# 72 unread matmuls ahead of TensorE's first work, in a fused attention and mixture-of-experts kernel

## Chip, cores and metric

The kernel runs on one core of a Trainium2 chip. The metric is the device time of one execution, in microseconds (us). The kernel before took 678.16 us (median of 3 runs, 677.88 to 678.31).

## The reference

One transformer block on 8 sequences of 512 tokens with 128 features. The first half is attention with 8 heads that share one key and one value head, the second a layer of 9 experts of which each token uses two.

```python
x = x + attn(layernorm(x))
#   q = x@Wq + bq + pe (8 heads of 128); k, v = split(x@Wkv + bkv); k = k + pe
#   softmax(causal(q @ k.T / sqrt(128))) @ v, heads joined, @ Wo
x = x + moe(layernorm(x))
#   top 2 of 9 experts by softmax(x@Wr), their weights scaled to sum 1
#   out = sum over the two: w_e * (silu(x@Wg[e]) * (x@Wu[e])) @ Wd[e]
```

## The kernel before, in words

All five engines have programs of their own, written out by hand in order; they meet at semaphores. SyncE (SP) starts the loads from memory. First comes `x` of sequence 0, then the constants, `wkv`, its bias and the positions (semaphore `ld_kv`), `wq` and its bias (`ld_q`), `wo`, `wr` and a table (`ld_o`), then the rest of `x` and the experts' weights.

**The start.** VectorE (DVE) takes the moments of sequence 0 (L975 to L982), GpSimd (POOL) raises the variance to the power -1/2 (L377), VectorE writes the normed rows `xn` (L989). TensorE (PE) waits for `ld_kv` and for `xn`, transposes `xn` (`project_x`, L514) and a part of `wkv` (L691), multiplies for the keys (`project_k`; the three matmuls of `pairs` are L499, L500 and L503, since each float32 product is a sum of three products of rounded parts), for head 0's queries, for the joined value and output weights (`value_weights`, L639) and for head 1's queries. Between these ScalarE (ACT) rounds (L806, L899, L810, L830), VectorE adds biases and takes the remainders of the rounding (L995, L1242, L1000, L1005, L1016), and POOL takes the remainder of the queries (L399). The first scores that need POOL's remainder are L499 to L503 with `kT` and `qT`; VectorE masks them at L1028.

**The attention.** `body(b, ...)` is one sequence; its eight steps `s` are the heads, and TensorE works on the scores of head `s` and on transposes (L575) and products with the values (L589, L594) of the head before. Sequence 0 is written out, sequences 1 to 6 are a loop `Fori(1, B - 2, 2)` of two bodies each, so it is passed three times and jumps back twice; sequence 7 is written out again. POOL's indirect DMAs (L388) send the rows to their experts' places in memory.

**The experts.** 72 tiles of 128 rows in 9 groups: groups 0 and 1 written out, a loop over six, and the last one written out. Rows come from memory (L725 transposes them), are multiplied (L499 to L503, L740, L751) and go back by indirect DMA (L474). In the end VectorE adds both results of each token to `x`, and SyncE stores it.

**What the change touches.** TensorE's program just ahead of `pe.wait_ge(ld_kv, LD_KV)`; VectorE's just ahead of `dve.wait_ge(ld_x0, 16)`; and `dve.memset(one_bf)` (L1252), which stood behind head 0's queries. `one_bf` is a 128 x 128 bfloat16 tile of ones, read before the change only by `ranks` (L630, L633) in sequence 1 and later. `o_bank` is PSUM bank 5, into which TensorE's L691 writes next, with start=True. The built program of TensorE has 4,436 instructions of 64 bytes (a weight load and a matmul for each product, waits, and registers). Counted from 0, its attention loop begins at 713 and its branch back is number 2256; the experts' loop begins at 3712 and its branch back is number 4054.

Of the kernel before, what the change touches and what calls it, by code (L numbers as in the profile page):

```python
# [111 lines left out]
def block_kernel(nc, x, wq, bq, wkv, bkv, wo, wr, wg, wu, wd, consts, dest, positions, out):  # L112
    ctx = ExitStack()
    with ctx:
        def sb(name, shape, dt=F32):
            return ctx.enter_context(nc.sbuf_tensor(name, shape, dt))

        def sem(name):
            return ctx.enter_context(nc.semaphore(name))
# [22 lines left out]
        one_bf = sb("one_bf", [128, 128], BF16)  # L142
# [96 lines left out]
        o_bank = bank[5]  # L239
# [10 lines left out]

        ld_x0 = sem("ld_x0"); ld_x = sem("ld_x"); ld_kv = sem("ld_kv"); ld_q = sem("ld_q")
        ld_o = sem("ld_o"); ld_moe = sem("ld_moe"); pool_pow = sem("pool_pow"); pool_e2 = sem("pool_e2")
        pe_wvT = sem("pe_wvT"); act_wvT = sem("act_wvT"); pool_wsum = sem("pool_wsum")
        pe_wvo = sem("pe_wvo"); pe_bvo = sem("pe_bvo")
# [238 lines left out]
        def _(pe):  # L495
# [12 lines left out]
            def project_x(b, first):  # L508

                pe.wait_ge(dve_xn, b + 1)  # L510
                if not first:
                    pe.wait_ge(dve_lg, b - 1)
                for t in range(QT):
                    last = pe.transpose(b_bank[:, t * 128:(t + 1) * 128], xn[:, t, :], ident)  # L514
                last.then_inc(pe_xnT, 1)
# [23 lines left out]
            def queries(b, h):  # L539

                if h == 0:
                    pe.wait_ge(dve_kT, b + 1)
                elif h == 3:
                    pe.wait_ge(dve_vw, 4 * b + 3)
                else:
                    pe.wait_ge(dve_q, 8 * b + h)
                pairs(a_bank[:, :], cols(wq_sb, h * D, (h + 1) * D), cols(xnT, 0, T)).then_inc(pe_q, 1)
# [98 lines left out]
            def body(b, first, last, odd):  # L646
# [3 lines left out]
                for s in range(H):  # L650
# [35 lines left out]
                    if s >= H - 2 and not last:  # L686
                        queries(b + 1, s - (H - 2))

            pe.wait_ge(ld_kv, LD_KV)
            project_x(0, True)  # L690
            pe.transpose(o_bank[:, 0:D], wkv_in[:, D:2 * D], ident).then_inc(pe_wvT, 1)  # L691
# [265 lines left out]
        def _(dve):  # L957
# [12 lines left out]
            def moments(b, which, st_, mv_):  # L970

                if not isinstance(b, int):
                    passed(dve)
                for t in range(QT):
                    ins = dve.bn_stats(st_[:, t, :], x_tile(b, t))  # L975
                link(ins)
                if not isinstance(b, int):
                    passed(dve)
                for t in range(QT):
                    ins = dve.bn_aggr(mv_[:, t, :], st_[:, t, :])  # L980
                link(ins)
                dve.tensor_scalar(veps[:, which, :], mv_[:, :, 1], EPS, None, ALU.add).then_inc(dve_var[which], 1)  # L982
# [201 lines left out]
            def body(b, first, last, odd):  # L1184
# [48 lines left out]
                            place(b - 1)  # L1233
                assert first or last or count["n"] - at == STEPS

            dve.wait_ge(ld_x0, 16)
            moments(0, 0, stats, mv)
            norm_in(0)
# [10 lines left out]
            dve.wait_ge(ld_o, LD_O)  # L1249

            dve.tensor_copy(lt_bf[:, :], cst[:, C_LT:C_LT + 128])
            dve.memset(one_bf[:, :], 1.0)  # L1252
            dve.tensor_copy(fill[:, :], cst[:, C_CAP:C_CAP + E])
            link(dve.tensor_copy(payload[:, :, :, D].bitcast(I32),
                                 dst0[:, 0:SCATTERS].rearrange("p (t k) -> p t k", k=TOPK)))
# [107 lines left out]
```

## Time and profile before

| | |
|---|---|
| median of 3 runs | 678.16 us |
| lowest, highest | 677.88, 678.31 us |
| profiled execution, span from first to last instruction | 676.8 us |
| median less that span | 1.36 us |
| mean granted TensorE clock | 0.975 |
| TensorE busy | 616.0 us, 91% |
| VectorE busy | 513.7 us, 76% |
| ScalarE, GpSimd busy | 391.4 us, 262.6 us |

The profile is one execution; of it the span is given, and the time of the same execution as the runs are timed is not listed apart. Starts are counted from the span's start. A row of the timeline gives start, duration, engine, line, operation, output and inputs, shape and count, and in brackets how long the engine had been idle and for whom. "issue" is idle time for which the profile shows no releaser. A matmul's duration includes its way through the array, so the rate at which matmuls follow is read from their starts. The granted clock is a share of 2.4 GHz: 1.00 is 2.4 and 0.50 is 1.2 GHz.

### The profile page before, as it was taken

Reading aid. Unit: us, or ns where it says so; the run is one execution under the profiler, and the core shown is the slowest. Engines: PE = TensorE matmul, PEld = TensorE weight load, DVE = VectorE, ACT = ScalarE, POOL = GpSimd, SP = SyncE. Lnnn points to the kernel's source line nnn. Section 1 sums busy time; section 2 is a strip of 40 time slices with the busy share of each in tenths; the row PEclk is TensorE's granted clock in tenths of the full one; section 3 lists DMA queues with packets and bytes.
Section 4 is the critical chain, followed back from the end, with each engine's and each line's share of the span. In section 5 each row is a group of like instructions: output and inputs, shape, how many; then the busy total and the mean of one; then the engine's idle time right before and its main releaser. Section 6 shows DMA issues by size and latency. Waiting matters only on the chain.

```text
span 676.8 us, 14140 instructions
## 1 busy us (share of the span) xinstructions
PE 616.0 (91%) x4031; PEld 544.6 (80%) x4032; DVE 513.7 (76%) x1703; ACT 391.4 (58%) x1127; POOL 262.6 (39%) x246
## 2 busy tenths in 40 slices
PE   3999999999989999996999999999997999999930
PEld 2788789888868988885888888888897999999930
DVE  5788788979868897884889798899678555656625
ACT  2577577756747775673676677676743444444410
POOL 4665332252163226124321621622445644444420
PEclk9999999999999999997999999999999999999985
DMA  9225000000010000000000000001113222222239
GB/s 263 64 64 150 23 1 1 10 25 0 2 33 0 0 8 24 0 3 24 13 1 1 32 1 1 29 5 32 33 44 96 75 63 63 56 59 66 59 115 282
DMA packets 42019, 30.91 MB, mean 46 GB/s; under 512 B 4992, under 2 KB 39392, under 8 KB 41952
## 3 DMA queue, kind: packets, MB, share of 16 engines
q1 hardware_dynamic: 37600, 21.16, 12.1%
q0 software_dynamic: 4352, 8.99, 3.9%
q8 instruction: 26, 0.43, 0.3%
q14 instruction: 41, 0.34, 0.2%
HBM read 17.93 MB, written 12.21 MB: 45 GB/s over the span
## 4 chain that ended last, share of the span: by engine, by line
PE 56%; issue 17%; DVE 10%; POOL 7%; DMA 3%; SPq 3%; ACT 3%; POOLq 0%; DVEq 0%
PE bank L499 9%; PE bank L503 9%; PE bank L500 9%; PE bank L575 6%; PE bank L751 6%; PE bank L589 5%; PE bank L594 4%; POOL qT L399 4%; PE bank L740 3%; DVE pr L1041 3%; POOL xs_dram L388 2%; SPq L363 2%; DVE pr L1028 1%; PE bank L725 1%; PE bank L556 1%
## 5 line engine op out<-in xcount | busy, mean ns | idle before, releaser
L399 POOL TENSOR_TENSOR qT<-qT_in,qT 128x512 fp32r<-128x512 f32 x64 | 84.8, 1326 | 216.7 <-ACT qT L830 215.1
L835 ACT ACTIVATE pr<-pr,nmax 128x128 f32<-128x128 f32 (+3 forms) x256 | 142.5, 559 | 39.0 <-DVE nmax L1028 36.9
L1028 DVE CUSTOM_DVE_ANT_0 pr<-bank,cst 128x128 f32<-128x128 f32 (+3 forms) x256 | 117.3, 489 | 48.2 <-PE bank L503 43.9
L843 ACT COPY pT<-bank 128x128 f32<-128x128 f32 (+3 forms) x256 | 105.4, 422 | 83.7 <-PE bank L575 81.2
L575 PE MATMUL bank<-cst,pr 128*128 128x128 f32 x640 | 104.6, 276 | 5.8 <-issue 5.5
L1041 DVE TENSOR_SCALAR pr<-pr,rinv 128x128 f32<-128x128 f32 (+3 forms) x256 | 102.2, 444 | 2.5 <-DVE rinv L1037 0.3
L474 POOL DMA_INDIRECT y_dram<-pr,wgu_in x72 | 69.1, 960 | 78.9 <-ACT pr L927 75.0
L589 PE MATMUL bank<-pT,vw 128*128 128x384 f32 (+2 forms) x384 | 95.1, 384 | 0.0
L575 PEld LDWEIGHTS bank<-cst,pr 128*128 128x128 f32 x640 | 79.1, 141 | 19.4 <-issue 8.9
L589 PEld LDWEIGHTS bank<-pT,vw 128*128 128x128 f32 x384 | 71.4, 190 | 24.3 <-issue 0.3
L499 PE MATMUL bank<-kT,qT 128*128 128x256 f32 (+2 forms) x192 | 81.5, 424 | 0.7 <-POOL qT L399 0.3
L388 POOL DMA_INDIRECT xs_dram<-payload,slot x64 | 62.7, 979 | 37.2 <-DVE slot L1112 20.7
L594 PE MATMUL bank<-pT,vw 128*128 128x128 f32 x512 | 69.5, 279 | 7.1 <-ACT pT L843 7.1
L927 ACT ACTIVATE pr<-bank,wgu_in 128x128 f32<-128x128 f32 x72 | 26.5, 368 | 77.4 <-PE bank L751 77.4
L594 PEld LDWEIGHTS bank<-pT,vw 128*128 128x128 f32 x512 | 62.2, 192 | 10.5 <-ACT pT L843 10.5
L503 PE MATMUL bank<-kT,qT 128*128 128x256 f32 (+2 forms) x192 | 65.6, 342 | 0.0
L500 PE MATMUL bank<-kT,qT 128*128 128x256 f32 (+2 forms) x192 | 65.0, 339 | 0.0
L751 PE MATMUL bank<-wd_sb,pT 128*128 x432 | 60.8, 278 | 0.6 <-ACT pr L927 0.6
L1274 DVE TENSOR_TENSOR pT<-pT,bank 128x352 f32<-128x352 f32 x72 | 37.4, 520 | 24.9 <-ACT pT L921 18.8
L751 PEld LDWEIGHTS bank<-wd_sb,pT 128*128 128x128 f32 x432 | 54.5, 194 | 0.8 <-issue 0.8
L499 PE MATMUL bank<-wgu_sb,xsT 128*128 x144 | 53.8, 373 | 1.5 <-issue 1.5
L835 ACT ACTIVATION_READ_ACCUMULATOR pr<-pr,nmax 128x1 f32 x256 | 48.8, 191 | 0.0
(152 smaller groups left out, 1229.5 us busy)
## 6 DMA issues: line engine op xcount, KB each, us to landing
wgu_in<-xs_dram SPq DMA_DIRECT2D x72, 65.0 KB, 1.9
x_all<-L_attn_x SPq DMA_DIRECT2D x8, 256.0 KB, 4.3
pT<-y_dram SPq DMA_DIRECT2D x8, 256.0 KB, 4.7
vw<-y_dram SPq DMA_DIRECT2D x8, 256.0 KB, 5.4
out<-x_all SPq DMA_DIRECT2D x8, 256.0 KB, 4.1
wgu_in<-L_ffn_Wg SPq DMA_DIRECT2D x9, 176.0 KB, 2.3
wgu_in<-L_ffn_Wu SPq DMA_DIRECT2D x9, 176.0 KB, 2.4
wd_sb<-L_ffn_Wd SPq DMA_DIRECT2D x2, 576.0 KB, 6.6
```

The source lines that it names most:

```text
L399: pool.tensor_tensor(qT[1][:, h % 2, :], qT_in[:, h % 2, :], qT[0][:, h % 2, :].bitcast(F32), ALU.subtract).then_inc(pool_ql, 1)
L499: pe.matmul(out, w[0], x[0], start=True, stop=False)
L500: pe.matmul(out, w[1], x[0], start=False, stop=False)
L503: return pe.matmul(out, w[0], x[1], start=False, stop=True)
L575: last = pe.transpose(t_bank[qt % 2][:, kt * 128:(kt + 1) * 128], pr[:, h % 2, PR[qt] + kt * 128:PR[qt] + (kt + 1) * 128], ident)
L589: pe.matmul(o_bank[:, kt * 128:q3], vw[:, kt, h * D:(h + 1) * D], pT[:, h % 2, kt, kt * 128:q3], start=(h == 0 and kt == 0), stop=False)
L594: last = pe.matmul(o_bank[:, q3:], vw[:, kt, h * D:(h + 1) * D], pT[:, h % 2, kt, q3:], start=False, stop=(h == H - 1 and kt == QT - 1))
L751: last = pe.matmul(bank[7][:, 0:D], hidT[:, i % 2, c * 128:(c + 1) * 128], wd_flat[:, bass.ds(e * (IC * D) + c * D, D)], start=(c == 0), s ...
L835: act.activation(p, p, ACT.Exp, bias=nmax[:, h % 2, qt:qt + 1], scale=-1.0, accum_out=rsum[:, h % 2, qt:qt + 1]).then_inc(act_p, 1)
L843: act.copy(pT[:, h % 2, 0:qt + 1, qt * 128:(qt + 1) * 128], t_bank[qt % 2][:, 0:(qt + 1) * 128].rearrange("p (k q) -> p k q", q=128)).then ...
L1028: dve.tensor_tensor_reduce(out=pr[:, h % 2, PR[qt]:PR[qt + 1]], in0=s_bank[qt], in1=cst[:, C_MASK + T - w:C_MASK + T], scale=-SCALE, scala ...
L1041: dve.tensor_scalar(p, p, rinv[:, h % 2, qt:qt + 1], None, ALU.mult).then_inc(dve_pn, 1)
```

## The change

VectorE writes the ones first of all, before it waits for `x`, and raises a new semaphore. TensorE waits for it and multiplies the ones by themselves 72 times, 128 x 128 by 128 x 128 in bfloat16, each with start=True into the first 128 columns of `o_bank`. Nothing reads that result. Then both engines go on as before. The built program of TensorE has 4,580 instructions, 144 more: 72 weight loads and 72 matmuls, instructions 16 to 159. Its attention loop begins at 857 with the branch back at 2400, its experts' loop at 3856 with the branch back at 4198.

```diff
@@ TensorE
+            pe.wait_ge(dve_one, 1)
+            for _ in range(72):
+                pe.matmul(o_bank[:, 0:128], one_bf[:, :], one_bf[:, :], start=True, stop=True)
             pe.wait_ge(ld_kv, LD_KV)
             project_x(0, True)
             pe.transpose(o_bank[:, 0:D], wkv_in[:, D:2 * D], ident).then_inc(pe_wvT, 1)
@@ VectorE
+            dve.memset(one_bf[:, :], 1.0).then_inc(dve_one, 1)
             dve.wait_ge(ld_x0, 16)
             moments(0, 0, stats, mv)
             norm_in(0)
@@ VectorE, behind queries(0, 0)
             dve.tensor_copy(lt_bf[:, :], cst[:, C_LT:C_LT + 128])
-            dve.memset(one_bf[:, :], 1.0)
             dve.tensor_copy(fill[:, :], cst[:, C_CAP:C_CAP + E])
```

The order of TensorE's instructions at the start of its program, as a difference between the two (`one_bf` is the tile of ones, `cst` holds the identity, `bank` any PSUM bank):

```order
 L494 UNCONDITIONAL_BRANCH
+L692 MATMUL bank<-one_bf 128x128 x72
 L514 MATMUL bank<-cst,xn 128x128 x4
-L691 MATMUL bank<-cst,pT 128x128
+L695 MATMUL bank<-cst,pT 128x128
 L499 MATMUL bank<-xnT,wk_sb 128x512
```

One row of 72 is new; the rest stands as before, with lines of the source moved by four.

VectorE's program from its start, of the changed kernel:

```order
L960 UNCONDITIONAL_BRANCH
L1240 MEMSET one_bf 128x128
L979 BN_STATS stats<-x_all 128x6 x4
L984 BN_AGGR mv<-stats 128x2 x4
L986 TENSOR_SCALAR veps<-mv 128x4
L993 TENSOR_SCALAR xn<-x_all,mv,rstd 128x128 x4
```

The memset has moved here from its place between the copies of `lt_bf` and `fill`.

## Rows read from the trace of the kernel before

**Rows 1.** The page: busy time of each engine, share of the span and count.

```profile
PE 616.0 (91%) x4031; PEld 544.6 (80%) x4032; DVE 513.7 (76%) x1703; ACT 391.4 (58%) x1127; POOL 262.6 (39%) x246
```

**Rows 2.** Timeline of TensorE, from its first matmul to 20.5 us.

```profile
8.94 1.09 PE L514 MATMUL bank<-cst,xn 128*128 128x128 f32 x4 [8.94 <-DVE xn L989]
9.82 0.42 PE L691 MATMUL bank<-cst,pT 128*128 128x128 f32 x1
...
13.83 0.76 PE L499 MATMUL bank<-xnT,wq_sb 128*128 128x512 f32 x1 [1.42 <-DVE kT_in L1000]
...
17.38 0.63 PE L500 MATMUL bank<-xnT,wq_sb 128*128 128x512 f32 x1
17.80 0.63 PE L503 MATMUL bank<-xnT,wq_sb 128*128 128x512 f32 x1
...
18.86 0.28 PE L500 MATMUL bank<-kT,qT 128*128 128x256 f32 x1
18.98 0.28 PE L503 MATMUL bank<-kT,qT 128*128 128x256 f32 x1
...
19.84 0.40 PE L500 MATMUL bank<-kT,qT 128*128 128x512 f32 x1
20.08 0.40 PE L503 MATMUL bank<-kT,qT 128*128 128x512 f32 x1
```

**Rows 3.** Timeline of the other engines in the same stretch.

```profile
15.49 0.75 DVE L1016 SCALAR_TENSOR_TENSOR qT_in<-bank,bq_sb,pe_sb 128x512 f32<-128x512 f32 x1
16.34 0.17 DVE L1252 MEMSET one_bf<- 128x128 bf16 x1
16.97 1.27 POOL L399 TENSOR_TENSOR qT<-qT_in,qT 128x512 fp32r<-128x512 f32 x1 [1.15 <-ACT qT L830]
19.41 0.29 DVE L1028 CUSTOM_DVE_ANT_0 pr<-bank,cst 128x128 f32<-128x128 f32 x1 [0.91 <-PE bank L503]
```

**Rows 4.** Windows: first part of each pass of the loop; PE, PEld, DVE, ACT, POOL, PEclk.

```profile
71.11:116.61 45.50, 44.39 (x282) 38.42 (x281) 38.00 (x132) 30.53 (x88) 13.45 (x11) 1.00 0.01 1
186.25:234.95 48.70, 45.06 (x282) 38.62 (x281) 39.17 (x141) 30.44 (x88) 18.62 (x17) 1.00 0.04 12
303.81:357.21 53.40, 47.38 (x282) 40.77 (x281) 39.23 (x141) 30.74 (x88) 18.72 (x17) 0.94 0.04 12
```

**Rows 5.** Timeline of TensorE behind the first and the second jump back.

```profile
189.02 0.60 PE L575 MATMUL bank<-cst,pr 128*128 128x128 f32 x4
193.67 1.16 PE L594 MATMUL bank<-pT,vw 128*128 128x128 f32 x8 [2.06 <-ACT pT L843]
...
309.68 0.67 PE L575 MATMUL bank<-cst,pr 128*128 128x128 f32 x2 [5.48 <-issue]
```

**Rows 6.** DMA queues, 32 to 187 us: packets, MB, share of the DMA engines.

```profile
q8 instruction: 8, 0.13, 0.4%
```

**Rows 7.** DMA queues, 186 to 302 us: the only instruction queue listed.

```profile
q14 instruction: 12, 0.10, 0.3%
```

**Rows 8.** DMA queues, 302 to 309 us.

```profile
q8 instruction: 3, 0.05, 3.2%
```

**Rows 9.** Windows from 0 to the start of three packets of q8; columns as above.

```profile
0.00:170.38 170.38, 156.04 (x942) 132.19 (x944) 136.87 (x464) 108.27 (x307) 72.67 (x66) 1.00 0.21 60
0.00:302.30 302.30, 283.46 (x1755) 241.64 (x1757) 248.43 (x863) 197.75 (x566) 115.54 (x103) 1.00 0.13 38
0.00:595.09 595.09, 562.88 (x3632) 493.36 (x3634) 471.15 (x1615) 366.66 (x1053) 236.39 (x219) 0.99 0.13 36
```

**Rows 10.** Timeline of TensorE: bfloat16 matmuls, and a wait in the experts' part.

```profile
125.83 0.24 PE L633 MATMUL bank<-oh_bf,one_bf 128*128 128x9 bf16 x4
...
523.02 0.33 PE L725 MATMUL bank<-cst,wgu_in 128*128 128x128 f32 x1 [3.13 <-DMA wgu_in<-xs_dram]
```

**Rows 11.** Windows: the two stretches of attention and experts at the lower clock.

```profile
308.96:315.79 6.83, 6.11 (x22) 5.24 (x22) 1.47 (x7) 3.19 (x10) 2.44 (x3) 0.50 0.11 33
524.00:527.41 3.41, 3.41 (x17) 3.35 (x16) 1.37 (x3) 0.88 (x3) 2.80 (x3) 0.50 0.29 78
```

More of the change, by code:

```diff
@@ L245, in r_bank @@
             return bank[1] if isinstance(b, int) and b == B - 1 else b_bank
-        ld_x0 = sem("ld_x0"); ld_x = sem("ld_x"); ld_kv = sem("ld_kv"); ld_q = sem("ld_q")
+        dve_one = sem("dve_one"); ld_x0 = sem("ld_x0"); ld_x = sem("ld_x"); ld_kv = sem("ld_kv"); ld_q = sem("ld_q")
         ld_o = sem("ld_o"); ld_moe = sem("ld_moe"); pool_pow = sem("pool_pow"); pool_e2 = sem("pool_e2")
```

## The prediction

> **What bounds the kernel now.** I read the page first: TensorE is busy for 616.0 of the span's 676.8 us, VectorE for 513.7 [rows 1]. What moves TensorE's work in time moves the end, so two places matter: where TensorE works at its lower clock and where it stands still.
>
> *The start.* The timeline shows TensorE's first matmul at 8.94 us, when VectorE has written `xn`, and gaps up to 13.83; from there it works without a gap [rows 2]. Two 512-column matmuls start 0.42 us apart at 17.38 and 17.80, two others of that shape 0.24 apart at 19.84 and 20.08 [rows 2]. 512 columns at 1.2 GHz are 0.427 us and at 2.4 GHz 0.213. So TensorE ran at the lower level until about 18.8 us. The page's clock column reads 1.00 there; it holds no event before the first rise, and I go by the spacing of the starts. That is what 72 matmuls in the idle 8 us can change.
>
> *The jump.* The three passes through the attention loop have equal work. Up to the same instruction (282 matmuls) they take 45.50, 48.70 and 53.40 us [rows 4]. The second pass pays 3.2 us behind its jump, where VectorE and ScalarE come late and TensorE waits 2.06 us for ScalarE [rows 5]. The third pays 4.70 us more than the second: TensorE stood 5.48 us with no releaser in the profile ("issue") [rows 5], and came back to 6.83 us at clock 0.50 [rows 11]. This is the dearest stall of the kernel, and it depends on where TensorE's code lies.
>
> **Why code matters.** Queue q8 moved 8 packets of 0.13 MB in the first pass, 16 KB each, or 256 instructions of 64 bytes [rows 6]; none in the second pass [rows 7]; 3 in the 7 us around the stall [rows 8]. I place them in the program by counting weight loads: before the packet at 170.38 us there were 944 [rows 9], which is instruction 2029, 19 before 2048 = 8 x 256. So q8 brings TensorE's code, a block when the fetch crosses into the next 256. The second pass fetched nothing, so blocks 2 to 8, over which the loop lies (713 to 2256), were all held, with block 9 as the last one loaded: eight blocks. The packet at 302.30 came behind weight load 1757 [rows 9], instruction 2232, 72 before the boundary 2304 = 9 x 256. The branch back stands at 2256. The fetch had read past the branch over that boundary, 48 instructions behind it; that called for block 10, which took the place of the oldest, block 2, where the loop begins. The jump then missed, and the other two packets brought blocks 2 and 3 back. At the first jump the fetch had not got so far. The packet at 595.09 fits: weight load 3634 is three behind the experts' branch (4054), whose next boundary, 4096, is 42 further on [rows 9].
>
> The Trainium skill, page "Runtime: NRT & Kernel Launch", section "Instruction fetch mechanics", gives TensorE 128 KiB of instruction memory in 16 KiB blocks. The trace agrees with eight blocks of 16 KB.
>
> **The change part by part.**
>
> *Code, the largest term.* 144 more instructions ahead of the loop move it to 857 to 2400, that is blocks 3 to 9. Again it lies over seven blocks, with block 10 as the last loaded: eight, and block 3, with the loop's start, is held. The next boundary, 2560, is now 160 instructions behind the branch, twice the 72 at which the fetch is seen ahead of the executed weight load. So no jump calls for another block and neither misses. The third pass then goes like the second: -4.70 us [rows 4]. The 3.2 us of the other engines' late start stays, since VectorE's and ScalarE's jumps are not changed; it is inside the 48.70. The bounds are 0 (the stall stays) and, on the other side, +4.70 (rival C). The experts' loop ends at 4198, 154 before a boundary; its jumps had no stall and get none.
>
> *72 matmuls.* They start at about 1 us, when the engines do and the memset (0.17 us [rows 3]) is done. The trace has no bfloat16 matmul of 128 columns. Nearest from below: 0.107 us each at the lower level, a quarter of the 0.427 of 512 columns; bfloat16 matmuls of 9 columns follow at 0.024 (four in 0.24 us, one lasting 0.17), so weight loads do not set more [rows 10]. From above: float32 transposes of 128 columns start 0.22 apart (1.09 for four, the last 0.42) [rows 2], and 0.11 at the upper level (0.60 for four) [rows 5]. I take 0.107, as the same number of columns. In the trace the clock rose 5.0 us after the gapless stretch began (13.83 to 18.8); with that, 47 go at 0.107 and 25 at 0.058, and they end at about 7.5 us, before `xn` is ready for the first transpose at 8.94 [rows 2]. All at 0.107 they would end at 8.7. At 0.22 and 0.11 they would end at 11.3 and hold the first transposes back by 2.4 us.
>
> *What the clock gives.* The four transposes shrink from 1.09 to 0.60 us: 0.49 earlier. From there ScalarE and VectorE carry the path, with the same durations: VectorE's `qT_in` at 15.49 has no idle time before it, so VectorE itself binds it, and it comes only 0.49 earlier, however fast TensorE is [rows 3]. POOL's remainder of the queries ends at 18.24 now, then at 17.75 [rows 3]. TensorE, which now works through 13.83 to 18.5 at half rate and gets there late, will then be waiting for POOL: the three matmuls of 256 columns start 17.80, 18.0, 18.12, the last ends 18.40, and VectorE's first mask comes at 18.5 in place of 19.41 [rows 2, 3]. Gain 0.9 us; I take it that the loads of `x`, for which VectorE waits ahead of that mask, are in by then. Bounds: -1.0, and +1.5 if the 72 overrun (2.4 late, less the 0.9); 0 if the clock has fallen back in the gaps.
>
> The Trainium skill, "TensorE: Matmul & The Clock Gate", Part 1, says that low clock is the default and that activity releases it, and idleness takes it back. By that the 72 matmuls raise it, and the gaps of the start could lose it again: then 0.0 to 0.5 of the 0.9 is left, 673.0 to 673.5 us in all. The rows decide nothing here: a gap of 2.06 us kept the clock [rows 4, 5], one of 3.13 us lost it [rows 10, 11].
>
> *The clock later on.* The 3.13 us wait at 519.9 is for a DMA, moves along and stays. The clock that it cost, 3.41 us at 0.50 [rows 11], is 1.7 us of work; whether it falls again is open, so 0 with 1.7 to either side.
>
> *VectorE.* The memset leaves a place from which VectorE runs into a wait for ScalarE, and goes to one where it waits for `x`: nothing. The new semaphore wait is met at 1 us.
>
> Sum against the span: 676.8 - 4.7 - 0.9 = 671.2; with the 1.36 us between span and median, **672.6 us**, 0.8% faster. The forecast's own range is 670.7 (the late clock loss spared) to 675.0 (one more such loss, or the 72 overrunning).
>
> **Rivals.** About 0.2% is what a measurement of this kernel can tell from no change.
>
> - *A. The clock gains nothing at the start*, because it falls back or does not rise; the code's shift still removes the stall: 678.16 - 4.7 = 673.5 us. For it: the gaps between 9 and 13.8 us. Chance 0.13.
> - *B. The stall stays*, because it is tied to the second jump in another way than by the boundary. 678.16 - 0.9 = 677.3 us, within 0.2%. For it: the profile names no releaser, and it is one event. Against it: three q8 packets at just that point, and none at the first jump. The page "Runtime: NRT & Kernel Launch" of the Trainium skill also says that a taken branch whose target is not in a window of two pages always forces a fetch; by that both jumps would miss in either kernel and the time would be this rival's. The second pass without a q8 packet speaks against it. Chance 0.15.
> - *C. Slower: now both jumps miss.* Place: the jumps at about 185 and 303 us. If the fetch reads on further than 160 instructions behind the branch, block 11 takes block 3's place each time; one more miss costs 4.7, and 678.16 + 4.7 - 0.9 gives 682.0 us. Against it: at the first jump of now it did not even go 48 on. Chance 0.10.
>
> **How the numbers follow.** The forecast has 0.62, A 0.13, B 0.15, C 0.10. The time is the forecast's. Forecast and A lie within 670.7 to 675.0 for the most part, some 0.7; to reach 8 in 10 the range takes in B as well: 670.7 to 677.5. Faster by over 0.2%: forecast and A, 0.75; within 0.2%: B, 0.15; slower: C, 0.10.
>
> **What would show it.** Right: behind the second jump TensorE goes on within 0.3 us; q8 has no packets between the end of the first pass and the end of the third; the first parts of pass two and three take 48.7 us each; the 512-column matmuls of the start follow at 0.23 us; VectorE's first mask is at 18.5. B is shown by a gap of 5 us with no releaser behind the second jump, C by one behind both, A by spacings of 0.43 us between 13 and 18 us. The prediction is wrong if q8's packets fall elsewhere than at multiples of 256 instructions, or if another gap opens in the loop.

## The result and the profile after

The changed kernel takes 672.73 us (median of 11 runs, 671.34 to 675.9); the kernel before, run beside it, 677.88 (11 runs, 673.67 to 679.9). The ratio is 0.9936, with a 95% interval of 0.9912 to 0.9961. The profiled execution took 672.89 us, with a span of 670.8.

The page of the changed kernel: TensorE is busy 3.4 us longer than in [rows 1], with 72 matmuls more, in a span that is 6.0 shorter.

```profile
span 670.8 us, 14284 instructions
PE 619.4 (92%) x4103; PEld 548.8 (82%) x4104; DVE 513.5 (77%) x1703; ACT 391.1 (58%) x1127; POOL 262.5 (39%) x246
```

Its timeline at the start, TensorE and then the other engines:

```profile
1.02 6.61 PE L692 MATMUL bank<-one_bf 128*128 128x128 bf16 x72 [1.02 <-DVE one_bf L1240]
8.76 0.63 PE L514 MATMUL bank<-cst,xn 128*128 128x128 f32 x4 [1.13 <-DVE xn L993]
10.16 0.47 PE L499 MATMUL bank<-xnT,wk_sb 128*128 128x512 f32 x1 [0.66 <-ACT xnT L810]
10.47 0.39 PE L500 MATMUL bank<-xnT,wk_sb 128*128 128x512 f32 x1
...
13.76 0.63 PE L500 MATMUL bank<-xnT,wq_sb 128*128 128x512 f32 x1
14.19 0.63 PE L503 MATMUL bank<-xnT,wq_sb 128*128 128x512 f32 x1
...
17.66 0.39 PE L499 MATMUL bank<-kT,qT 128*128 128x256 f32 x1 [0.23 <-POOL qT L399]
```

```profile
14.85 0.75 DVE L1020 SCALAR_TENSOR_TENSOR qT_in<-bank,bq_sb,pe_sb 128x512 f32<-128x512 f32 x1
16.33 1.27 POOL L399 TENSOR_TENSOR qT<-qT_in,qT 128x512 fp32r<-128x512 f32 x1 [1.15 <-ACT qT L834]
18.43 0.29 DVE L1032 CUSTOM_DVE_ANT_0 pr<-bank,cst 128x128 f32<-128x128 f32 x1 [0.58 <-PE bank L503]
```

The 72 end at 7.63 us, 1.13 ahead of the first transpose, and the four transposes take 0.63 in place of 1.09 [rows 2]. At 13.76 and 14.19 two 512-column matmuls are 0.43 apart again: TensorE is back at its lower level. It costs little there, since the scores now wait for POOL (0.23 us), as foreseen, and VectorE's first mask comes at 18.43 in place of 19.41 [rows 3]. Of these 0.98 us, 0.18 are not the clock's: `x` landed earlier, and VectorE began on it at 3.36 us in place of 3.54.

Windows of the same three first parts as in [rows 4] (the clock is the third number from the end), and of two stretches of the start:

```profile
70.12:115.62 45.50, 44.39 (x282) 38.42 (x281) 38.02 (x132) 30.55 (x88) 13.44 (x11) 1.00 0.00 1
184.67:233.45 48.78, 45.10 (x283) 38.63 (x282) 39.19 (x141) 30.45 (x88) 18.61 (x17) 1.00 0.04 12
302.28:351.36 49.08, 46.42 (x283) 40.10 (x282) 39.16 (x141) 30.55 (x88) 18.59 (x17) 0.97 0.04 12
...
6.13:12.95 6.82, 3.37 (x34) 2.34 (x32) 5.17 (x8) 2.00 (x4) 3.36 (x2) 1.00 1.04 295
12.95:16.37 3.42, 3.18 (x6) 1.84 (x7) 2.44 (x7) 1.24 (x2) 2.11 (x4) 0.50 1.12 312
```

The third pass's first part shrank from 53.40 to 49.08 us, and the whole third pass from 122.25 to 118.31 (windows, before and after):

```profile
303.81:426.06 122.25, 115.35 (x719) 99.37 (x718) 99.03 (x357) 78.48 (x226) 41.07 (x37) 0.97 0.03 10
302.28:420.59 118.31, 114.35 (x719) 98.65 (x718) 99.38 (x357) 78.29 (x226) 40.91 (x37) 0.99 0.03 10
```

In the timeline behind the second jump the 5.48 us of [rows 5] are gone: the first transposes follow the last matmul ahead of the jump by 0.24 us. What is left is the wait for ScalarE that the second pass always had:

```profile
302.28 0.40 PE L503 MATMUL bank<-xnT,wq_sb 128*128 128x512 f32 x1
302.52 0.49 PE L575 MATMUL bank<-cst,pr 128*128 128x128 f32 x3
...
309.68 1.67 PE L594 MATMUL bank<-pT,vw 128*128 128x128 f32 x7 [2.04 <-ACT pT L847]
```

And the DMA queues from 175 to 427 us, that is from the end of the first pass to behind the third, list one instruction queue, not q8 (compare [rows 7, 8]):

```profile
q14 instruction: 26, 0.21, 0.3%
```

So of the 6.0 us, 1.0 is gained by the first mask and 3.9 in the third pass; the first pass (114.79 us for 115.37) and the part after the loop are shorter by 0.6 and 0.5 us, which nothing in the forecast accounts for.

### The profile page after: what moved, and what is told of

It is laid out like the page before. It is cut to its first block, busy times and chain, and to the rows that moved or that the text cites. A ratio compares the mean times of both kernels' runs of the same rounds, so it can differ in the third digit from the quotient of the medians.

```text
span 670.8 us, 14284 instructions
## 1 busy us (share of the span) xinstructions
PE 619.4 (92%) x4103; PEld 548.8 (82%) x4104; DVE 513.5 (77%) x1703; ACT 391.1 (58%) x1127; POOL 262.5 (39%) x246
## 4 chain that ended last, share of the span: by engine, by line
PE 55%; issue 17%; DVE 11%; POOL 7%; ACT 3%; DMA 3%; SPq 3%; DVEq 0%; POOLq 0%
PE bank L499 9%; PE bank L503 9%; PE bank L500 9%; PE bank L755 6%; PE bank L575 6%; PE bank L589 5%; PE bank L594 5%; POOL qT L399 4%; PE bank L744 3%; DVE pr L1045 3%; POOL xs_dram L388 2%; SPq L363 2%; ACT pr L839 1%; DVE pr L1032 1%; PE bank L729 1%
## 5 line engine op out<-in xcount | busy, mean ns | idle before, releaser
L575 PE MATMUL bank<-cst,pr 128*128 128x128 f32 x640 | 103.2, 273 | 0.5 <-ACT pT L847 0.2
L575 PEld LDWEIGHTS bank<-cst,pr 128*128 128x128 f32 x640 | 78.4, 140 | 13.6 <-issue 3.3
L503 PE MATMUL bank<-kT,qT 128*128 128x256 f32 (+2 forms) x192 | 65.0, 338 | 0.0
```

Source lines behind the costliest of these rows:

```text
L503: return pe.matmul(out, w[0], x[1], start=False, stop=True)
L575: last = pe.transpose(t_bank[qt % 2][:, kt * 128:(kt + 1) * 128], pr[:, h % 2, PR[qt] + kt * 128:PR[qt] + (kt + 1) * 128], ident)
```

## The experiments

Each run moves the loop by some number of instructions, with matmuls of one column where no clock is wanted. Each kernel had 12 runs, and in each of the three sets 35 runs of before stand beside them. A matmul of one column computes nothing that is read. "Runs above 677.3" in the tables counts the runs on the far side of the gap between the two groups into which the times of before fall.

**Code alone, clock alone, neither.** The short diffs against the changed kernel:

```diff
@@ e1_code (and e6_code_again)
             for _ in range(72):
-                pe.matmul(o_bank[:, 0:128], one_bf[:, :], one_bf[:, :], start=True, stop=True)
+                pe.matmul(o_bank[:, 0:1], one_bf[:, :], one_bf[:, 0:1], start=True, stop=True)
@@ e2_clock: behind the 72 of 128 columns
+            for _ in range(56):
+                pe.matmul(o_bank[:, 0:1], one_bf[:, :], one_bf[:, 0:1], start=True, stop=True)
@@ e3_neither: as e1_code, with range(128)
@@ e4_twenty: as e1_code, with range(20)
```

> The 72 matmuls multiply one column instead of 128: the same 144 instructions ahead of the loop, hardly any work. They compute nothing that is read. Theory (the gain is the code's place): the second jump back has no stall, q8 has no packet between the end of the first pass and the end of the third, and the first part of pass three takes 48.7 us to 49.1; the first mask of VectorE stays at 19.3 to 19.4 us; the time is 4.7 us below before, about 673.5. Rival (the gain is TensorE's clock): the stall of 5.5 us is there, the first mask is at 19.4, and the time is that of before within 0.5 us.

> The 72 matmuls of 128 columns as in the change, then 56 of one column: 256 instructions in all, so the loop lies against the blocks as it did before (its branch back is 48 instructions ahead of a block's end). The 56 should take 1.4 to 3 us and end before xn is ready. Theory (place): the stall behind the second jump is back, with three packets of q8 around it, pass three's first part takes 53 us; only the start's 0.9 us is gained, so about 677. Rival (clock): no stall, first mask at 18.4, time as after the change, 672.7.

> 128 matmuls of one column: 256 instructions, the loop lies against the blocks as before, and no work that lifts the clock. Theory (place) and rival (clock) both expect the time of before within 0.5 us, the stall behind the second jump and the first mask at 19.4. A third theory, that any added instructions shift the stall away, expects no stall and 673.5.

> 20 matmuls of one column: 40 instructions, the branch back is number 2296, 8 ahead of a block's end, and the loop lies over blocks 2 to 8. Theory (place: the fetch reads past the branch over the block's end and calls for a ninth block): both jumps miss, q8 has packets behind both, the first parts of pass two and three take 53 us each, and the time is 4.7 us above before, about 682.6. Rival (the stall belongs to the second jump, whatever the place): as before, 677.9. Rival (any shift takes it away): 673.5.

| kernel | instructions added | median, us (lowest to highest) | runs above 677.3 | ratio to before (95%) |
|---|---|---|---|---|
| before | 0 | 678.86 (674.13 to 681.39) | 24 of 35 | |
| e1_code | 144 | 674.92 (673.0 to 678.52) | 1 of 12 | 0.9955 (0.9934 to 0.9976) |
| e2_clock | 256 | 674.6 (672.96 to 681.26) | 3 of 12 | 0.9964 (0.9934 to 0.9994) |
| e3_neither | 256 | 679.99 (675.42 to 681.55) | 11 of 12 | 1.002 (0.9996 to 1.0043) |
| e4_twenty | 40 | 673.98 (671.89 to 676.92) | 0 of 12 | 0.9946 (0.9924 to 0.9967) |

The times of before fall into two groups, with medians 674.94 and 679.25, 4.3 us apart. The one profiled execution of before had the stall. That the upper group is the runs with the stall is read from the distance and from the profiles: e3's profiled execution, in the upper group at 679.65 us, has it, and the profiled executions of all the other changed kernels, below 677.3, don't. Where a count of stalls is given below, it is a count of times above 677.3.

e1_code against e3_neither is the clean pair: neither lifts the clock, both add matmuls in idle time, both have moved the memset, and they differ in the place of the loop. 144 instructions take the stall away, 256 do not. One run of e1_code, 678.52 us, is above the line; it was not profiled, so whether it stalled is open. In e3_neither the third pass goes as before, with TensorE without a releaser and q8 back (timeline; then the DMA queues, 302 to 313 us; then the windows of the second and third pass's first parts):

```profile
310.66 0.88 PE L575 MATMUL bank<-cst,pr 128*128 128x128 f32 x3 [6.55 <-issue]
```

```profile
q8 instruction: 3, 0.05, 2.4%
```

```profile
185.97:234.87 48.90, 45.08 (x283) 38.61 (x281) 39.17 (x141) 30.47 (x88) 18.62 (x17) 1.00 0.04 12
303.72:358.08 54.36, 47.01 (x283) 40.60 (x282) 39.24 (x141) 30.77 (x88) 18.69 (x17) 0.94 0.04 12
```

e2_clock missed its expectation. It has e3's place, but the stall in 3 runs of 12 where e3 has it in 11. Its profiled execution, at 672.96 us, had no packet of q8 from 170 to 423 us, where e3's had one at the second jump. Place makes the stall possible; something that the warm start may shift (its first mask came at 18.90, e3's at 19.80) decides whether it happens. What that is, no run here tells.

e4_twenty refuted what I expected, and fits only the rival that any shift takes the stall away, which e3 speaks against: no run with a stall, where both jumps were to miss. So either the blocks begin elsewhere than I put them, or they are not pushed out as I thought.

**The clock alone, and where the blocks begin.** e5_after_again is the change itself, e6_code_again is e1_code; e7 and e8 add 17 and 10 matmuls of one column.

```diff
@@ e7_seventeen: as e1_code, with range(17)
@@ e8_ten: as e1_code, with range(10)
```

> The change as it stands, beside e6 on the same chip, for the worth of the clock alone. Theory (the 128 columns buy 0.9 us at the start): the median is 0.9 us below that of e6_code_again, between 0.3 and 1.5. Rival (the clock buys nothing; all of the gain is the code's place): the two medians agree within 0.3 us. A second rival (the clock buys more, since work that comes earlier also meets the later clock losses otherwise): 2 us or more apart.

> 72 matmuls of one column again, beside e5 on the same chip: no stall behind a jump in any run, so its times lie together (673 to 678), without the two groups that the kernel before shows (674 to 675.5 and 677.4 to 681.4), and 4 us below the upper group.

> 17 matmuls of one column, 34 instructions. The run with 20 of them had no stall, which fits blocks that begin 15 or more instructions ahead of where I had them (the engine's program then has 15 or more instructions in front of the 4,436). If they begin 16 ahead, this loop begins 5 instructions ahead of a block's end and lies over eight blocks, and the ninth that the last one calls for pushes the first out: both jumps miss in every run, q8 has packets behind both, and the time is that of the stalled runs of before and 4.7 us more, 683 to 684. If they begin 20 or more further ahead, or place is not what counts: no stall (674), or the two groups of before.

> 10 matmuls of one column, 20 instructions: with blocks that begin 16 ahead, the branch back is 12 ahead of a block's end in place of 32, the loop on seven blocks. Theory (the fetch that reads past the branch over the block's end causes the stall): now it always gets there, so the stall is behind both jumps or at least behind the second in every run: 679 to 684, no run in the lower group. Rival (the stall is tied to something else, as the timing of the second jump): two groups as before, three quarters of the runs at 679.

| kernel | instructions added | median, us (lowest to highest) | runs above 677.3 | ratio to before (95%) |
|---|---|---|---|---|
| before | 0 | 678.16 (672.97 to 681.47) | 21 of 35 | |
| e5_after_again | 144 | 673.8 (671.55 to 676.86) | 0 of 12 | 0.9927 (0.9902 to 0.9952) |
| e6_code_again | 144 | 674.28 (673.11 to 677.01) | 0 of 12 | 0.9956 (0.9927 to 0.9986) |
| e7_seventeen | 34 | 673.29 (671.9 to 674.56) | 0 of 12 | 0.9935 (0.991 to 0.9961) |
| e8_ten | 20 | 673.54 (672.38 to 674.62) | 0 of 12 | 0.9941 (0.9912 to 0.997) |

The clock is worth 0.5 us between the medians of e5 and e6, and drawing again from the two sets of 12 gives -0.8 to +1.8: inconclusive, as both nothing and the forecast's 0.9 lie inside. e7 and e8, without any warm start, are as fast as the change. For e8 neither named outcome came: a stall in every run was expected or, by the rival, two groups as before, and there is one group at 673.5.

The profiled execution of e5_after_again shows why the clock's gain is not firm. The clock rose, but was lost at 12.08 us, and the mask came at 19.40, as in before's profile (windows at either level, then VectorE's timeline):

```profile
5.25:12.08 6.83, 3.83 (x42) 2.80 (x40) 4.27 (x7) 2.00 (x4) 4.22 (x4) 1.00 1.11 310
12.08:18.91 6.83, 5.18 (x12) 3.56 (x13) 4.11 (x9) 1.82 (x3) 3.17 (x3) 0.50 0.86 241
```

```profile
19.40 0.29 DVE L1032 CUSTOM_DVE_ANT_0 pr<-bank,cst 128x128 f32<-128x128 f32 x1 [1.00 <-PE bank L503]
```

One profile against one says little here, since the mask's time varies by itself. In the three profiled executions with the 72 full matmuls (after, e2, e5) it came at 18.43, 18.90 and 19.40 us; in the eleven without them between 19.33 and 20.60, with a median of 19.76. So the start does come earlier with the warm start, by about 0.9 us between the medians. How much of it reaches the end is what the runs leave open.

**Hunting the zone in which both jumps must miss.** If eight blocks are held and the oldest is pushed out, there must be a place where the loop lies over eight and asks for a ninth. By this theory e4, e7 and e8 left only starts of the blocks 35 to 47 instructions ahead of where the prediction had them; e9, e10 and e11 cover all of these, and the fourth kernel steps back from e3.

```diff
@@ e9_two, e10_five, e11_eight, e12_120: as e1_code, with range(2), range(5), range(8), range(120)
```

> 2 matmuls of one column, 4 instructions. Runs with 20, 34, 40 and 144 instructions had no stall. Theory P (place): blocks begin 35 to 47 instructions ahead of where I had them; then before's branch back is the last 1 to 13 instructions of block 8 and its loop begins near the end of block 2, and there is a zone, 7 instructions wide, in which the loop lies over eight blocks and a ninth is called for, so both jumps miss in every run (pass two's and pass three's first part 53 us each, time 683). 4 instructions are in this zone if the blocks begin 44 to 47 ahead; else two groups of times as before, with the upper one at 679. Rival F (in flight: the stall comes when the jump is taken while a block is being loaded, whichever blocks are held): no shift makes the first jump miss as well in every run; here about as before, or fewer runs in the upper group.

> 5 matmuls of one column, 10 instructions. P: in the zone if the blocks begin 38 to 44 ahead: both jumps miss in every run, 683 us; if they begin 45 to 47 ahead the loop has passed the zone and no run has the stall (674); if 35 to 37, two groups as before. F: no run with two stalls; the upper group at 679 smaller than before's or gone.

> 8 matmuls of one column, 16 instructions. P: in the zone if the blocks begin 32 to 38 ahead: both jumps miss in every run, 683 us; else no stall, 674. Exactly one of the three runs e9 to e11 has to lie in the zone (or two at its edge), or P is wrong. F: 674, no stall.

> 120 matmuls of one column, 240 instructions, 16 short of a whole block: the branch back lies 16 further ahead of the block's end than before. P: the fetch has to read 16 further past the branch to call for the next block, so the stall is rarer than with 256 instructions (e3_neither, 11 of 12 runs in the upper group at 680) or gone: most runs at 675. F: a load that starts later against the branch does not start at all before the jump: the same. Neither: as e3, 680.

| kernel | instructions added | median, us (lowest to highest) | runs above 677.3 | ratio to before (95%) |
|---|---|---|---|---|
| before | 0 | 679.14 (673.32 to 681.78) | 30 of 35 | |
| e9_two | 4 | 674.47 (673.08 to 677.12) | 0 of 12 | 0.9944 (0.9917 to 0.9971) |
| e10_five | 10 | 674.46 (672.75 to 675.6) | 0 of 12 | 0.9933 (0.9911 to 0.9955) |
| e11_eight | 16 | 674.07 (673.13 to 675.92) | 0 of 12 | 0.9931 (0.9908 to 0.9954) |
| e12_120 | 240 | 675.32 (673.47 to 676.65) | 0 of 12 | 0.9944 (0.992 to 0.9969) |

None lies in such a zone, so the expectations' theory P is wrong in this part: a block that the loop needs is not simply the oldest of eight and pushed out. Just 4 instructions more (e9) are enough to lose the stall in all 12 runs, and so are 16 fewer than 256 (e12). Blocks matter: 0 and 256 instructions have the stall in most runs without the warm start (82 of 116 runs of before in all, 11 of 12 of e3) and in 3 of 12 with it (e2); the seven distances 4, 10, 16, 20, 34, 40 and 240 have it in none of 84, and 144, with and without the warm start, in at most 1 of 47.

The packets of q8 say more. In e10_five the ninth came at 183 us, 1,030 weight loads in, ahead of the first jump, and none followed up to 440 us (DMA queues 183 to 184 us; 184 to 440 us; windows to the packet):

```profile
q8 instruction: 1, 0.02, 7.7%
```

```profile
q14 instruction: 26, 0.21, 0.3%
```

```profile
0.00:183.25 183.25, 169.46 (x1029) 143.92 (x1030) 147.71 (x504) 118.30 (x337) 74.38 (x67) 1.00 0.20 56
```

e4, e7, e8 and e11 had their ninth at 182 to 185 us as well. In before the ninth came only at 302.30, 11 weight loads ahead of the end of the second pass (1757 of 1768, as the windows count them) [rows 9], and the stall followed. In e3_neither the packet in its place came at 303.44, one weight load ahead of that end. In e9_two it came at 303.7, between the last weight load of the second pass (1770, L503) and the first of the third (L575), and there was no stall (windows to the packet; the timeline of the weight loads, then of the matmuls, across the jump):

```profile
0.00:303.70 303.70, 286.50 (x1768) 244.82 (x1770) 248.79 (x869) 198.89 (x568) 115.67 (x104) 0.99 0.13 38
```

```profile
303.63 0.19 PEld L503 LDWEIGHTS bank<-xnT,wq_sb 128*128 128x128 f32 x1
303.86 0.48 PEld L575 LDWEIGHTS bank<-cst,pr 128*128 128x128 f32 x3
```

```profile
303.86 0.40 PE L503 MATMUL bank<-xnT,wq_sb 128*128 128x512 f32 x1
304.10 0.49 PE L575 MATMUL bank<-cst,pr 128*128 128x128 f32 x3
```

At the first jump the same packet does no harm. In e11_eight it came at 185.04, 11 weight loads ahead of the end of the first pass (1047 of 1058), as close to that jump as before's to the second, and TensorE went on without a gap (windows to the packet, and TensorE's timeline across the first jump):

```profile
0.00:185.04 185.04, 171.09 (x1045) 145.22 (x1047) 148.97 (x507) 119.64 (x340) 74.19 (x67) 1.00 0.20 55
```

```profile
186.56 0.40 PE L503 MATMUL bank<-xnT,wq_sb 128*128 128x512 f32 x1
186.80 0.49 PE L575 MATMUL bank<-cst,pr 128*128 128x128 f32 x3
```

So both profiles with the stall (before, e3) have a packet just ahead of the second jump, and the other profiles have none ahead of it. But a packet close to a jump is not enough: e11's took 1.36 us and was still on its way when the last weight load of the pass began at 186.33, and e9's began at the jump itself. This speaks against rival F as well (the jump is taken while a block is on its way, and all is fetched anew), unless something more sets the second jump apart. What calls for the packet there, and why it costs so much, stays open.

## Why the prediction was right, and where its reasons were not

*The time*: 672.6 forecast, 672.73 measured, within the range and with its sign. By the interval of the ratio the gain is 2.6 to 6.0 us; the forecast's was 5.6.

*The stall is the largest term*: shown. -4.70 us forecast for the third pass, -3.9 in the profile, as that pass now met a clock loss of its own (0.50 from 309.91 to 313.33 us) behind its wait for ScalarE; e1_code alone gives a ratio of 0.9955. One thing was missed: the stall is not in every run of before. The sum took it from one profile as fixed, and the median of before happens to be a run that has it. Against before's lower group (674.71 here, 4 of its 11 runs) the change gains about 2 us. The forecast's size held because most runs stall. That the one profiled execution was of the commoner kind was partly luck.

*Why the stall goes*: this step failed. The prediction said that the fetch reads 48 instructions past the branch, that the tenth block pushes out the one in which the loop begins, and that 160 instructions of distance make it safe. Moving the loop by 4 to 40 instructions the same way, which brings the branch closer to the supposed boundary or over it, ended the stall too, in 72 runs of 72 (e4, e7 to e11). That a shift by a whole block of 256 instructions brings the stall back is borne out (e3 against e1 and e12); the pushing out is refuted by e9 to e11, and the distances 48, 72 and 160 did not tell a place with the stall from one without. That the change would be safe came out right, but not for the reason given; the true one stays open. The Trainium skill's 16 KiB blocks ("Runtime: NRT & Kernel Launch", "Instruction fetch mechanics") agree with the packets of q8 (0.13 MB in 8 [rows 6]) and with e3. Its rule in the same section, that a taken branch out of a window of two pages forces a fetch, does not fit TensorE here: passes two and three of the changed kernel had no packet of q8 at all.

*The 72 matmuls*: their end at 7.63 us, for 7.5 forecast, fits the 0.107 us that was chosen for the lower level: the clock rose at 6.13, by when 48 are done, and the other 24 at 0.056 end at 7.5, the last one's way through the array aside.

*The clock's gain of 0.9 us*: near in the profile of the change (18.43 for 18.5), by the steps given: 0.46 by the transposes, then VectorE's chain, then POOL as the last to wait for. Without the 0.18 us by which `x` landed earlier, which is luck, it would have been 0.8. Rival A's event, with its spacing of 0.43 us, happened in the same trace, between 12.95 and 16.37 us, and was hidden behind POOL; in e5's it lasted to 18.91, and the mask came at 19.40. Over runs the clock is worth 0.5 us with zero inside the interval, so the term was taken too firmly: it is borne out for the first mask and not shown for the kernel's time.

*The late clock loss*: 3.41 us at 0.50 from 518.13, as before's from 524.00 [rows 11]. It stayed.

*Rivals B and C*: neither came. C's mechanism is the same pushing out and falls with it.

## What to carry to other kernels

Ahead of judging an edit to the start of a program, look for an "issue" wait behind a jump of a long loop and for instruction-queue packets around it: a few instructions more or less ahead of the loop can be worth more than what the edit is about. Test such a gain with instructions that do nothing, at several counts and at a whole block; here 4 idle instructions gave about as much as 72 full matmuls (ratios 0.9944 and 0.9936). And do not take a stall from a single profile as fixed: run the kernel often enough to see whether its times fall into two groups.

## What was not expected of the hardware

- The same program stalls in some runs and not in others (82 of 116 runs of before above 677.3 us), 4.3 to 5.2 us apart by the groups' medians in the three larger sets.
- With the loop in the same place against the blocks, the stall came in 11 of 12 runs without the warm start and in 3 of 12 with it. Chance gives a difference as large as this, either way, about once in 360.
- A packet of q8 11 weight loads ahead of the first jump did nothing (e11); one as far ahead of the second jump went with the stall (before).
- After a stall q8 fetched the loop's blocks anew as the third pass went through them: 6 packets between 309 and 420 us in before, none in the changed kernel.
- A wait of 2.04 us for ScalarE, at the same place in the loop, was followed by a clock loss of 3.42 us in the changed kernel's third pass; one of 2.12 us in its second was followed by none.
